# A graph network on one core: 46 of 832 gathered columns per pass move from GpSimd to ScalarE, VectorE and SyncE

## The chip, the core and the metric

The kernel runs on one core of a Trainium2 chip. The metric is the device time of one execution in microseconds (us), lower is better. The engines are called as in the profile: PE (TensorE), DVE (VectorE), ACT (ScalarE), POOL (GpSimd), SP (SyncE); PEld is TensorE's loading of weights, and SPq, ACTq are DMA issues from the queues of SP and ACT.

## What is computed

A graph has 6,250 nodes with 128 features each and 106,250 edges (`src`, `dst`, sorted by `dst`). Four blocks follow each other, each added to `x`:

```python
h = relu(layernorm(x)); x = x + L0(h)   # GCN: out[d] = sum over edges of dinv[s]*dinv[d]*H[s]
h = relu(layernorm(x)); x = x + L1(h)   # filter from edge_attr: sum of h[s] * W(edge)
h = relu(layernorm(x)); x = x + L2(h)   # 4 EdgeConv layers: max over edges of theta(x[s] - x[d]) + phi(x[d])
h = relu(layernorm(x)); x = x + L3(h)   # 2 GCN layers
```

In each layer every edge needs the row of its source node, and each node the sum or maximum over its edges.

## The kernel before

The edges are padded to 128 x 832: partition p holds 832 neighbouring edges, so column t is one edge of each of the 128 partitions. L0, the four layers of L2 and the two of L3 each run one **pass** over the 832 columns (function `passing`), seven passes in all. L1 has a loop of its own, which the change doesn't touch.

Before a pass a table with a row of 128 numbers for each node has been written to DRAM (`table`) from a copy in SBUF (`TBL`). A block of the program ends there, and all engines meet. In the pass, five engines work on a ring `RING_T` of 64 columns (4 chunks of 16, `RING = 4`, `WIDE = 16`):

- POOL (`pool_part`, L973) issues one indirect DMA for each column t: 128 rows of `table`, picked by the 128 node numbers `INDEX[:, t]`, land in the ring's slot t % 64. Before chunk c it waits until chunk c - 4 has been stored (`stored`).
- DVE (`dve_part`, L1007) runs along the column axis: value(t) = value(t - 1) * keep + row(t) for sums, or max(value(t - 1) + reset, row(t)), where keep or reset tell whether the edge has the same `dst` as the one before. Each step reads the one before from PSUM (`CHAINED`, a ring of `PSUM_COLS = 32` columns) and the row from the ring. It waits once for each group of 4 columns (a **quad**) until their gathers have landed (`landed`), and until ACT has lifted old quads out of PSUM (`lifted`).
- ACT (`act_part`, L1025) copies each quad of running values from PSUM back into the ring's slots.
- SP (`sp_part`, L1040) stores each chunk of 16 columns to `run_rows` in DRAM. In the first pass it also clears a chunk of `fill_rows` (L1051) for each one.
- PE does nothing in a pass until its end.

After column 831 the runs that go over partitions are joined, POOL gathers for each node the row at which its run ends (`run_ends`, L832, from `run_rows`), DVE, ACT and PE compute the layer's dense part and the next table, and SP writes that to DRAM (`store_table`). `X` in SBUF (`XF`) holds the residual stream.

Of the kernel before, what the change touches and what calls it, by code (L numbers as in the profile page):

```python
# [17 lines left out]
P = 128  # L18
# [27 lines left out]
PSUM_COLS = 32  # L46
# [26 lines left out]
def gnn_kernel(nc, x, src, dst, edge_attr, edge_weight, w0, b0, gamma, beta, w_in2f, w_f1, b_f1,  # L73
               w_f2, b_f2, w_o1, b_o1, w_o2, b_o2, theta_w, theta_b, phi_w, phi_b, w1, b1, w2, b2, out):
    f32, i32, u32, bf16 = mybir.dt.float32, mybir.dt.int32, mybir.dt.uint32, mybir.dt.bfloat16
    ALU = mybir.AluOpType
# [3 lines left out]
    with ctx:  # L80
# [37 lines left out]
        acc_dram = [dram(f"acc{k}", (N_PAD + P, F)) for k in range(ACCS)]  # L118
        run_view = run_rows[0:E_PAD, :].rearrange("(p t) f -> p (t f)", t=T)
# [25 lines left out]
        neutral = sb("neutral", [2, F])  # L145
# [66 lines left out]
        ATT = sb("ATT", [KA, 4, P])  # L212
        GH = FT[:, :, 0:QUAD * P]
# [11 lines left out]
        RING_T = WORK[:, :].rearrange("p (t f) -> p t f", f=F)  # L225

# [29 lines left out]
        acc_in = [sem(f"acc_in{i}") for i in range(2)]  # L256
        spread, compared = sem("spread"), sem("compared")
# [23 lines left out]
        class Total:  # L281

            gathers = 0
# [32 lines left out]
        with nc.Block() as block:  # L316
# [19 lines left out]
            @block.vector  # L336
            def _(dve):
                dve.memset(X[:, NT - 1, :], 0.0).then_inc(consts, 1)
                dve.memset(zeros[:], 0.0)
                dve.memset(neutral[:], -BIG)  # L340
# [56 lines left out]
        with nc.Block() as block:  # L397
# [124 lines left out]
            .rearrange("p (t e) -> p t e", e=BLOCK)  # L522
        splits = [range(0, NT * 3 // 4), range(NT * 3 // 4, NT)]
# [55 lines left out]
        def store_table(sp):  # L579
            for g in range(NG):  # L580
                sp.wait_ge(table_ready, g + 1)
                sp.dma_start(group_rows(table, g), TBL[:, gsl(g), :]).then_inc(table_out, 16)

        with nc.Block() as block:
            @block.vector
            def _(dve):
# [8 lines left out]
                                  ALU.is_equal).then_inc(hot, 1)  # L595
                st.did(dve.tensor_copy(node, iota_i[:, 0:NT]))
# [13 lines left out]
                st.did(dve.memset(CHAIN[:], 0.0))  # L610
                st.join()
# [72 lines left out]
            def _(pe):  # L684
# [16 lines left out]
                pe.wait_ge(cp_done, 1)  # L701
                nc.tensor.matmul(bank(7)[:, 0:NT], upper[:], deg[:], start=True, stop=True)
# [26 lines left out]
                pe.wait_ge(src_sb, 2 * TB)  # L729
                for j in range(QUAD):  # L730
                    nc.tensor.transpose(bank(0)[0:KA, j * F:(j + 1) * F], WB[:, j, :], ident[:])
# [112 lines left out]
        def update(block, index, base, post, norm_x, weights, finish, before, scatter=False):  # L844
# [36 lines left out]
            def _(dve):  # L881
                st = Steps(dve, order_v)
                before["dve"](dve, st)

# [60 lines left out]
            @block.sync  # L945
            def _(sp):
                before["sp"](sp)
                store_table(sp)
                sp.wait_ge(table_out, 16 * NG)

        def passing(maximum, pbase, fill=False):
# [4 lines left out]
            base = total.gathers  # L956
# [8 lines left out]
            quads = -(-(T - DIRECT) // QUAD)  # L965

            def pool_part(pool):
# [24 lines left out]
            def dve_part(dve, st):  # L992
# [4 lines left out]
                def arrived(t):  # L997
                    dve.wait_ge(landed[t // QUAD % len(landed)], base + 16 * QUAD * (t // SPAN + 1))

                for t in range(T):  # L1000
                    if t % QUAD == 0:
                        wait(dve, lifted, t // QUAD - PSUM_COLS // QUAD + 1)
                        arrived(t)
# [24 lines left out]
            def pe_part(pe):  # L1028
                pe.wait_ge(reduced, T)
# [6 lines left out]
            def sp_part(sp):  # L1036
# [6 lines left out]

                if fill:
                    sp.wait_ge(blanked, 1)
                for c in range(COUNT):
# [5 lines left out]
                    for first, n in parts if c == LAST else [(0, WIDE)]:  # L1052
# [5 lines left out]
                        store(c, first, n)  # L1058
                wait(sp, patched, pbase + 16)
# [11 lines left out]
        def layer(maximum, index, post, norm_x, weights, finish, scatter=False):  # L1071

            before = passing(maximum, total.patches, scatter)
            base = list(total.rows)
            with nc.Block() as block:
                update(block, index, base, post, norm_x, weights, finish, before, scatter)
            clear()
            total.gathers += 16 * QUAD * ROUNDS
# [54 lines left out]
        layer(False, idx_sum, post_gcn(None), True, [WT[:, 1, :]], (None, plain_rows), scatter=True)  # L1133
# [265 lines left out]
        with nc.Block() as block:  # L1399
            @block.sync  # L1400
            def _(sp):
                def table_rows(g):
                    sp.wait_ge(table_ready, g + 1)
                    sp.dma_start(group_rows(table, g), TBL[:, gsl(g), :]).then_inc(table_out, 16)
# [10 lines left out]
                sp.wait_ge(table_out, 16 * NG)  # L1415

# [102 lines left out]
        layer(True, idx_max, post_edgeconv(True), True, [W12[:, 0, :]], (gcn_rows, None))  # L1519
# [5 lines left out]
        last = passing(False, total.patches)  # L1525
        base = list(total.rows)
        with nc.Block() as block:
# [9 lines left out]
            def _(dve):  # L1537
                st = Steps(dve, order_v)
                last["dve"](dve, st)
                for g in range(NG):  # L1540
# [50 lines left out]
```

## Time and profile before

| | |
|---|---|
| time, median of 3 runs | 9799.5 us (9797.51 to 9799.77) |
| the profiled execution: its own time, and its span | 9787.61 us, 9785.9 us |
| POOL busy | 7281.9 us (74% of the span), 7137 instructions |
| DVE, ACT, PE busy | 3219.7 (33%), 1395.7 (14%), 1649.3 us (17%) |
| DMA engines in the passes | about 0.34 busy (104 GB/s); 0.46 in the first |

The profile's span runs from the first to the last instruction. A busy share is an average over unlike stages: the passes and L1 have different limits, so what counts for the change is the stretch of a pass.

### The profile page before, as it was taken

Reading aid. Unit: us, or ns where it says so; the run is one execution under the profiler, and the core shown is the slowest. Engines: PE = TensorE matmul, PEld = TensorE weight load, DVE = VectorE, ACT = ScalarE, POOL = GpSimd, SP = SyncE. Lnnn points to the kernel's source line nnn. Section 1 sums busy time; section 2 is a strip of 40 time slices with the busy share of each in tenths; the row PEclk is TensorE's granted clock in tenths of the full one; section 3 lists DMA queues with packets and bytes.
Section 4 is the critical chain, followed back from the end, with each engine's and each line's share of the span. In section 5 each row is a group of like instructions: output and inputs, shape, how many; then the busy total and the mean of one; then the engine's idle time right before and its main releaser. Section 6 shows DMA issues by size and latency. Waiting matters only on the chain. (4 is left out here: it accounts for less than half of the span.)

```text
span 9785.9 us, 51629 instructions
## 1 busy us (share of the span) xinstructions
PE 1649.3 (17%) x9025; PEld 1446.4 (15%) x9025; DVE 3219.7 (33%) x10505; ACT 1395.7 (14%) x2873; POOL 7281.9 (74%) x7137
## 2 busy tenths in 40 slices
PE   2000058888862000100001000010001000010000
PEld 1000047777752000100001000010001000010000
DVE  4222344444433222322223222232223222232223
ACT  2111121111113111111111111111111111111110
POOL 5777778888874777777777777777777777777777
PEclk6555566777766555555555555555555555555555
DMA  6444445555543333333333333333333333333333
GB/s 230 156 156 159 152 82 76 78 78 76 76 76 103 104 104 107 110 104 104 104 105 108 108 104 104 116 97 108 105 104 108 104 104 108 104 106 105 104 104 112
DMA packets 467444, 1065.07 MB, mean 109 GB/s; under 512 B 156535, under 2 KB 276193, under 8 KB 412587
## 3 DMA queue, kind: packets, MB, share of 16 engines
q0 software_dynamic: 320736, 464.07, 22.2%
q1 hardware_dynamic: 143480, 597.45, 16.6%
q14 instruction: 265, 2.16, 0.1%
q10 hardware_dynamic: 2940, 1.00, 0.1%
q8 instruction: 23, 0.38, 0.0%
HBM read 517.80 MB, written 552.72 MB: 109 GB/s over the span
## 5 line engine op out<-in xcount | busy, mean ns | idle before, releaser
L973 POOL DMA_INDIRECT WORK<-table,S x5824 | 5495.2, 944 | 1988.2 <-issue 1772.8
L1007 DVE SCALAR_TENSOR_TENSOR psum<-psum,RESET,WORK 128x128 f32<-128x128 f32 x3320 | 1191.1, 359 | 2972.7 <-DMA WORK<-table,S 2883.6
L1025 ACT COPY WORK<-psum 128x512 f32<-128x512 f32 (+1 forms) x1456 | 850.6, 584 | 6466.6 <-DVE psum L1007 6465.3
L1007 DVE SCALAR_TENSOR_TENSOR psum<-psum,KEEP,WORK 128x128 f32<-128x128 f32 x2490 | 893.3, 359 | 2227.2 <-DMA WORK<-table,S 2153.7
L1155 POOL DMA_INDIRECT acc<-TOT,stage x832 | 1300.5, 1563 | 271.6 <-issue 197.3
L1031 PE MATMUL psum<-ident,WORK 128*128 128x128 f32 x7 | 3.1, 447 | 7319.1 <-ACT WORK L1025 7319.1
L1031 PEld LDWEIGHTS psum<-ident,WORK 128*128 128x128 f32 x7 | 1.3, 182 | 7320.3 <-DVE WORK L1007 7320.3
L1360 DVE SCALAR_TENSOR_TENSOR BASE<-psum,WEIGHT,BASE 128x128 f32<-128x128 f32 x832 | 234.3, 344 | 759.8 <-PE psum L1230 759.8
L1229 PE MATMUL psum<-WF2G,FT 128*128 128x128 f32 x1664 | 419.1, 344 | 0.0
L1230 PE MATMUL psum<-W21Q,ATT 81*128 81x128 f32 x1664 | 415.8, 341 | 0.0
L1240 PE MATMUL psum<-BASE 128*128 128x128 f32 x1664 | 321.3, 355 | 278.2 <-ACT TOT L1289 217.2
L1229 PEld LDWEIGHTS psum<-WF2G,FT 128*128 128x128 f32 x1664 | 349.2, 259 | 0.0
L1230 PEld LDWEIGHTS psum<-W21Q,ATT 81*128 81x128 f32 x1664 | 346.3, 257 | 0.0
L1218 PE MATMUL psum<-ATT,W1Q 81*128 81x128 f32 x1664 | 333.1, 362 | 0.0
L1240 PEld LDWEIGHTS psum<-BASE 128*128 128x128 f32 x1664 | 288.1, 261 | 303.6 <-DVE BASE L1340 176.8
L1334 DVE SCALAR_TENSOR_TENSOR BASE<-BASE,KEEP,WORK 128x128 f32<-128x128 f32 x832 | 290.0, 349 | 109.9 <-issue 66.2
L1289 ACT COPY TOT<-psum 128x512 f32<-128x512 f32 x208 | 121.7, 585 | 1248.8 <-DMA acc<-TOT,stage 1244.6
L1218 PEld LDWEIGHTS psum<-ATT,W1Q 81*128 81x128 f32 x1664 | 282.9, 257 | 66.4 <-issue 65.6
L1340 DVE SCALAR_TENSOR_TENSOR BASE<-psum,SRCF,lower 128x128 f32<-128x128 f32 x832 | 287.5, 345 | 1.6
L832 POOL DMA_INDIRECT NR<-run_rows,idx_max x196 | 203.0, 1035 | 85.3 <-issue 58.5
L832 POOL DMA_INDIRECT NR<-run_rows,idx_sum x147 | 161.0, 1096 | 65.8 <-issue 42.4
L842 DVE TENSOR_TENSOR NR<-NR,WORK 128x768 f32<-128x768 f32 (+2 forms) x63 | 56.0, 889 | 292.6 <-DMA WORK<-carry_rows 100.0
(243 smaller groups left out, 2052.8 us busy)
## 6 DMA issues: line engine op xcount, KB each, us to landing
run_rows<-WORK SPq DMA_DIRECT2D x357, 1024.0 KB, 4.0
WORK<-table,S POOLq DMA_INDIRECT x5824, 2.5
fill_rows<-BASE SPq DMA_DIRECT2D x52, 1024.0 KB, 6.9
WORK<-fill_rows SPq DMA_DIRECT2D x104, 512.0 KB, 3.6
table<-TF SPq DMA_DIRECT2D x56, 384.0 KB
WORK<-carry_rows SPq DMA_DIRECT2D x49, 384.0 KB, 6.5
acc<-TOT,stage POOLq DMA_INDIRECT x832, 3.4
acc<-Z SPq DMA_DIRECT2D x12, 1024.0 KB
```

Of the source, the lines that this page charges most:

```text
L832: pool.indirect_dma_start(NR[:, g % 2, t, :], None, run_rows, table_row(run_rows, index[:, k:k + 1])).then_inc(rows_landed[g % 2], 16)
L973: pool.indirect_dma_start(RING_T[:, b * WIDE + k, :], None, table, table_row(table, INDEX[:, t:t + 1]))\
L1007: dve.scalar_tensor_tensor(out, before, scale[:, t:t + 1], RING_T[:, t % SPAN, :], op0, op1)\
L1025: act.copy(RING_T[:, t % SPAN:t % SPAN + n, :], CHAINED[:, t % PSUM_COLS:t % PSUM_COLS + n, :])\
L1155: pool.indirect_dma_start(acc_dram[a], bass.IndirectOffsetOnAxis(stage[:, h, j % HALF:j % HALF + 1].bitcast(u32), 0), TOT[:, j // QUAD % 2 ...
L1218: m = nc.tensor.matmul(bank(2 + q % 2)[:, j * P:(j + 1) * P], W1Q[:, j, :], ATT[:, q % 4, :], start=True, stop=True)
L1229: nc.tensor.matmul(o, GH[:, q % 2, j * P:(j + 1) * P], WF2G[:], start=True, stop=False)
L1230: m = nc.tensor.matmul(o, ATT[:, q % 4, :], W21Q[:, j, :], start=False, stop=True)
L1240: m = nc.tensor.matmul(bank(1)[:, j * F:(j + 1) * F], SAME[:, q % 4, j, :], MSG[:, q % 2, j, :], start=True, stop=True)
L1334: dve.scalar_tensor_tensor(HX[:, s, :], HX[:, s - 1 if s else 2 * QUAD - 1, :], KEEP[:, ds(t, 1)], FILL[:, h, k, :], ALU.mult, ALU.add)\
L1340: dve.scalar_tensor_tensor(SAME[:, q % 4, j, :], bank(6 + q % 2)[:, j * P:(j + 1) * P], SRCF[:, ds(t, 1)], lower[:], ALU.is_equal, ALU.mul ...
L1360: dve.scalar_tensor_tensor(MSG[:, q % 2, j, :], bank(4 + q % 2)[:, j * F:(j + 1) * F], WEIGHT[:, ds(n * QUAD + j, 1)], HX[:, q % 2 * QUAD ...
```

## The change

In each of the seven passes POOL leaves out 46 fixed columns, the list `AWAY`: 23 go to ACT (`BY_ACT`, columns 60, 92, ... 764), 11 to DVE (`BY_DVE`, 108, 172, ... 748) and 12 to SP (`BY_SP`, 84, 148, ... 788). 786 gathers are left.

- **A transposed table.** At the pass's start PE transposes the 49 tiles of `TBL`, and ACT copies them in 13 pieces from PSUM into `XF`, which then holds feature f of node n at partition f (`TT`). `X` has to leave `XF` meanwhile: SP writes it to a new DRAM tensor `x_park` beside the table's groups (at the end of L1, and of the last layer of L2), and loads it back in a pass's last chunks, after chunk 48 of 52 (`unpark`; in L0 `reload` reads the input again).
- **A picked column.** For each of its 128 edges ACT or DVE copies one column of `TT` (128 partitions x 4 bytes, as uint8, at an offset that stands in a register) into column e of `PICKED`. The register comes from `ROWB`, an SBUF table of byte offsets made once, 32 numbers by one load instruction (`row_offsets`). ACT does 16 edges in each quad, from ten quads before the column's quad on; DVE does 2 edges ahead of each step, for 64 steps. PE then transposes `PICKED` into PSUM, and ACT copies it into the ring's slot (`homed`), two quads ahead of the column's own.
- **A fetched column.** SP issues one DMA for each of the 128 edges, 512 bytes from `table` into one partition of the ring's slot; 64 after the store of chunk c - 4 and 64 after that of chunk c - 3, where c is the column's chunk.
- The chain's ring in PSUM shrinks from 32 to 24 columns, since banks 6 and 7 now serve the transposes. `ROWB` costs 46 small DVE operations and one PE transpose in the set-up stage.

```diff
-PSUM_COLS = 32
+PSUM_COLS = 24
+BY_ACT = [t for t in range(60, 772, 32)]
+BY_DVE = [t for t in range(108, 772, 64)]
+BY_SP = [t for t in range(84, 800, 64)]
+FROM_TT = sorted(BY_ACT + BY_DVE)
+AWAY = BY_ACT + BY_DVE + BY_SP
+EDGES = 16
+X_BLOCK = 48
+STEP_EDGES = 2
...
+        def park(sp, g):
+            sp.dma_start(group_rows(x_park, g), X[:, gsl(g), :]).then_inc(x_parked, 16)
+
+        def unpark(sp):
+            sp.dma_start(XF[:, :], x_park.rearrange("(p t) f -> p (t f)", p=P)).then_inc(x_back, 16)
...
+                for k, (t, size) in enumerate([(t, 4) for t in BY_ACT + BY_DVE] + [(t, 4 * F) for t in BY_SP]):
+                    i = dve.tensor_single_scalar(AWAY_F[:, k:k + 1], SRCF[:, t:t + 1], float(size), ALU.mult)
...
+        def row_offsets(engine, k, first, n, size=4):
+
+            return nc.values_load_multi_w_load_instructions(
+                ROWB[k:k + 1, first:first + n], engines=[engine], min_val=0, max_val=(N_PAD - 1) * size,
...
                     for k in range(WIDE):
                         t = c * WIDE + k
+                        if t in AWAY:
+                            continue
...
+                def pick_edges(t):
+                    for j, col in enumerate(BY_DVE):
+                        first = (t - (col - P // STEP_EDGES - 2 * QUAD)) * STEP_EDGES
...
+                        if first % 32 == 0:
+                            held_rows["dve"] = row_offsets(mybir.EngineType.DVE, len(BY_ACT) + j, first, 32)
+                        for e in range(first, first + STEP_EDGES):
+                            i = dve.tensor_copy(PICKED[:, s, e:e + 1].bitcast(u8),
+                                                TT[:, ds(held_rows["dve"][e % 32], 4)])
...
+                    pick_edges(t)
+                    if t in BY_SP:
+                        j = BY_SP.index(t)
+                        dve.wait_ge(fetched[j % 2], 16 * P * (j // 2 + 1))
+                    if t in FROM_TT:
+                        dve.wait_ge(homed, FROM_TT.index(t) + 1)
...
+                for q, (t, n) in enumerate(tt_quads):
+                    act.wait_ge(tt_turned, q + 1)
+                    act.copy(TT_TILES[:, t:t + n, :],
+                             bank(6 + q % 2)[:, 0:n * P].rearrange("f (t p) -> f t p", p=P)).then_inc(tt_copied, 1)
+                wait(act, tt_copied, len(tt_quads))
                 for q in range(quads):
+                    pick_edges(q)
+                    for j, col in enumerate(FROM_TT):
+                        if q == col // QUAD - 2:
+                            c = col // WIDE
+                            act.wait_ge(off_turned, j + 1)
+                            wait(act, stored[c % RING], c // RING * 16)
+                            act.copy(RING_T[:, col % SPAN, :], bank(6 + j % 2)[:, 0:P]).then_inc(homed, 1)
...
+                def fetch(after):
+
+                    for j, col in enumerate(BY_SP):
+                        c = col // WIDE
+                        k = after - max(c - RING, -1)
+                        parts_of = ((0, 64), (64, 64)) if c >= RING else ((0, 128),)
...
+                        for a in range(first, first + n, 32):
+                            rows = row_offsets(mybir.EngineType.SP, len(BY_ACT) + len(BY_DVE) + j, a, 32, 4 * F)
+                            for e in range(32):
+                                sp.dma_start(RING_T[a + e:a + e + 1, col % SPAN, :].bitcast(u8),
+                                             flat_table[:, ds(rows[e], 4 * F)]).then_inc(fetched[j % 2], 16)
```

How the instructions stand, by the built programs (line numbers of the changed kernel are higher than those of before). POOL at the start of the first pass, before, then now; WORK is the ring, S holds the node numbers:

```order
L973 DMA WORK<-table,S 128x128 x64
L973 DMA WORK<-table,S 128x128 [waits stored0]
L973 DMA WORK<-table,S 128x128 x15
L973 DMA WORK<-table,S 128x128 [waits stored1]
L973 DMA WORK<-table,S 128x128 x15
```

```order
L1035 DMA WORK<-table,S 128x128 x63
L1035 DMA WORK<-table,S 128x128 [waits stored0]
L1035 DMA WORK<-table,S 128x128 x15
L1035 DMA WORK<-table,S 128x128 [waits stored1]
L1035 DMA WORK<-table,S 128x128 x13
```

The first 64 columns lose column 60, and the chunk of columns 80 to 95 loses 84 and 92; the waits stay where they were.

ACT from the start of the first pass, before, then now; XF is the transposed table, FE the picked columns, ROWB the offsets:

```order
L903 UNCONDITIONAL_BRANCH [waits barrier_Pool_Activation_PE_DVE_SP_release]
L1025 COPY WORK<-psum 128x512 [waits reduced] x207
L1025 COPY WORK<-psum 128x256 [waits reduced]
L556 ACTIVATE norm<-norm 128x6 [waits var_ready]
L560 ACTIVATE FE<-XF,norm 128x128 [waits norm_ready]
```

```order
L1121 COPY XF<-psum 128x4x128 [waits tt_turned] x12
L1121 COPY XF<-psum 128x128 [waits tt_turned]
L1134 COPY WORK<-psum 128x512 [waits reduced,tt_copied]
L1134 COPY WORK<-psum 128x512 [waits reduced] x4
L999 TENSOR_LOAD ROWB
L1114 REGISTER_ALU
L1114 COPY FE<-XF 128x4
```

The last two rows then stand 16 times before the next copy of a quad (L1134), and a TENSOR_LOAD ahead of every second such set, for 184 quads in a row.

SP in the first pass's second and third chunks, before, then now:

```order
L1051 DMA fill_rows<-BASE 128x2048 [waits lifted]
L1040 DMA run_rows<-WORK 128x2048 [waits lifted]
L1051 DMA fill_rows<-BASE 128x2048 [waits lifted]
L1040 DMA run_rows<-WORK 128x2048 [waits lifted]
L1051 DMA fill_rows<-BASE 128x2048 [waits lifted]
```

```order
L1195 DMA fill_rows<-BASE 128x2048 [waits lifted]
L1166 DMA run_rows<-WORK 128x2048 [waits lifted]
L999 TENSOR_LOAD ROWB [waits stored1]
L1184 DMA WORK<-table 1x512 x32
L999 TENSOR_LOAD ROWB
L1184 DMA WORK<-table 1x512 x32
L1195 DMA fill_rows<-BASE 128x2048 [waits lifted]
```

Between two stores 64 fetches of 1 x 512 bytes now stand, behind two loads of 32 offsets, in two of every four chunks.

## Rows read from the trace of the kernel before

**Rows 1.** Page, part 1: busy us, share of the span, instructions.

```profile
PE 1649.3 (17%) x9025; PEld 1446.4 (15%) x9025; DVE 3219.7 (33%) x10505; ACT 1395.7 (14%) x2873; POOL 7281.9 (74%) x7137
```

**Rows 2.** Page, part 4: shares of the chain that ended last, by engine.

```profile
POOL 8%; issue 3%; DMA 0%; DVE 0%; ACT 0%; SPq 0%; POOLq 0%; DVEq 0%
```

**Rows 3.** Page, part 5: groups; busy us, mean ns, idle before and what ended it.

```profile
L973 POOL DMA_INDIRECT WORK<-table,S x5824 | 5495.2, 944 | 1988.2 <-issue 1772.8
L1007 DVE SCALAR_TENSOR_TENSOR psum<-psum,RESET,WORK 128x128 f32<-128x128 f32 x3320 | 1191.1, 359 | 2972.7 <-DMA WORK<-table,S 2883.6
L1025 ACT COPY WORK<-psum 128x512 f32<-128x512 f32 (+1 forms) x1456 | 850.6, 584 | 6466.6 <-DVE psum L1007 6465.3
```

**Rows 4.** Timeline inside a pass: start us, length us, what [idle before].

```profile
5050.46 0.94 POOL L973 DMA_INDIRECT WORK<-table,S  x1 [0.30 <-issue]
5050.53 1.54 DVE L1007 SCALAR_TENSOR_TENSOR psum<-psum,RESET,WORK 128x128 f32<-128x128 f32 x4 [3.37 <-DMA WORK<-table,S]
5050.93 0.58 ACT L1025 COPY WORK<-psum 128x512 f32<-128x512 f32 x1 [4.33 <-DVE psum L1007]
5051.71 0.94 POOL L973 DMA_INDIRECT WORK<-table,S  x1 [0.30 <-issue]
...
5056.64 0.32 SPq L1040 DMA_DIRECT2D run_rows<-WORK  x1
```

**Rows 5.** Line 973 alone: ns min/median/max, first and last start.

```profile
L973 POOL DMA_INDIRECT WORK<-table,S x5824: 940/944/1012, 129.0 to 9694.8; - x195
```

**Rows 6.** Timeline of ACT in the set-up stages: short operations.

```profile
18.51 0.30 ACT L423 ACTIVATE WF2L<-psum 128x128 f32<-128x128 f32 x1
18.66 0.30 ACT L425 COPY WO<-psum 128x128 f32<-128x128 f32 x1
...
26.62 0.23 ACT L435 ACTIVATE cols<-cols 128x1 f32<-128x1 f32 x1
```

**Rows 7.** Groups by form: one ACT copy at two sizes.

```profile
L576 ACT COPY FT<-psum 128x512 f32<-128x512 f32 x64 | 37.5, 586 | 192.9 <-PE psum L567 192.8
...
L576 ACT COPY FT<-psum 128x256 f32<-128x256 f32 x64 | 24.3, 379 | 4.4 <-PE psum L567 4.3
```

**Rows 8.** Timeline of SP and ACT queues: DMA issues of one or two rows.

```profile
31.45 0.24 SPq L791 DMA_DIRECT2D run_rows<-Z  x1
...
1506.42 0.26 SPq L1183 DMA_DIRECT2D S<-src_rows  x1
...
8.39 0.57 ACTq L375 DMA_DIRECT2D rowb<-in_L_gnn_b_f  x1
```

**Rows 9.** Timeline of DVE in L1's loop, where registers set the addresses.

```profile
1502.74 1.12 DVE L1360 SCALAR_TENSOR_TENSOR BASE<-psum,WEIGHT,BASE 128x128 f32<-128x128 f32 x4
1503.78 0.15 DVE L1350 SCALAR_TENSOR_TENSOR pick<-rank,SCAT 128x4 f32<-128x4 f32 x1
```

**Rows 10.** Timelines at three places: POOL gathers beside DVE work in SBUF alone.

```profile
9717.67 0.96 DVE L1545 TENSOR_TENSOR NR<-NR,dinv 128x768 f32<-128x768 f32 x1
9717.76 1.68 POOL L832 DMA_INDIRECT NR<-run_rows,idx_sum  x1 [0.30 <-issue]
...
4085.87 0.56 DVE L1393 TENSOR_SCALAR FE<-NR 128x768 f32<-128x768 f32 x1
4085.97 1.28 POOL L832 DMA_INDIRECT NR<-run_rows,idx_max  x1 [0.30 <-issue]
...
43.53 0.23 DVE L542 TENSOR_SCALAR norm<-mv 128x6 f32<-128x6 f32 x1
...
43.56 0.94 POOL L780 DMA_INDIRECT NR<-dst_blocks,idx_first  x1 [0.31 <-issue]
```

**Rows 11.** Groups by form: PE's transposes of 128 x 128.

```profile
L567 PE MATMUL psum<-ident,FE 128*128 128x128 f32 x392 | 80.3, 357 | 265.2 <-ACT FE L560 144.9 <-DVE FE L1393 80.7 <-DVE FE L1092 39.4
```

**Rows 12.** DMA issues by line: count, KB each, median us to landing.

```profile
run_rows<-WORK SPq DMA_DIRECT2D x357, 1024.0 KB, 4.0
...
run_rows<-WORK SPq DMA_DIRECT2D x7, 128.0 KB, 2.3
```

More of the change, by code:

```diff
@@ L883, in _ @@
                 before["dve"](dve, st)
+                wait(dve, x_back, 16 * x_loads)
                 def front(g):
@@ L947, in _, with passing @@
                 before["sp"](sp)
-                store_table(sp)
+                store_table(sp, x_loads == 1)
                 sp.wait_ge(table_out, 16 * NG)
-        def passing(maximum, pbase, fill=False):
-            base = total.gathers
+                wait(sp, x_parked, 16 * NG if x_loads == 1 else 0)
+        def row_offsets(engine, k, first, n, size=4):
+            return nc.values_load_multi_w_load_instructions(
+                ROWB[k:k + 1, first:first + n], engines=[engine], min_val=0, max_val=(N_PAD - 1) * size,
+                skip_runtime_bounds_check_because="the offsets are made of node numbers below N_PAD")[1]
+        def passing(maximum, pbase, fill=False, x_from=None):
+            gathered = list(total.gathers)
+            arrival = {}
+            for t in range(T):
+                i = t // QUAD % len(landed)
+                gathered[i] += 0 if t in AWAY else 16
+                arrival[t // QUAD] = gathered[i]
+            total.gathers = gathered
             scale = RESET if maximum else KEEP
@@ L1028, in pe_part @@
             def pe_part(pe):
+                for q, (t, n) in enumerate(tt_quads):
+                    wait(pe, tt_copied, q - 1)
+                    for k in range(n):
+                        m = nc.tensor.transpose(bank(6 + q % 2)[:, k * P:(k + 1) * P], TBL[:, t + k, :], ident[:])
+                    m.then_inc(tt_turned, 1)
+                wait(pe, tt_copied, len(tt_quads))
+                for j, col in enumerate(FROM_TT):
+                    wait(pe, homed, j - 1)
+                    if col in BY_ACT:
+                        k = BY_ACT.index(col)
+                        s = k % 2
+                        pe.wait_ge(built_a, k + 1)
+                    else:
+                        k = BY_DVE.index(col)
+                        s = 2 + k % 2
+                        pe.wait_ge(built_v, k + 1)
+                    nc.tensor.transpose(bank(6 + j % 2)[:, 0:P], PICKED[:, s, :], ident[:]).then_inc(off_turned, 1)
                 pe.wait_ge(reduced, T)
@@ L1042, in store @@
                         .then_inc(stored[b], 16)
+                def fetch(after):
[3 more added lines that the diff above has]
+                        parts_of = ((0, 64), (64, 64)) if c >= RING else ((0, 128),)
+                        if not 0 <= k < len(parts_of):
+                            continue
+                        first, n = parts_of[k]
+                        if k == 0:
+                            wait(sp, stored[c % RING], c // RING * 16)
+                        for a in range(first, first + n, 32):
[3 more added lines that the diff above has]
+                                             flat_table[:, ds(rows[e], 4 * F)]).then_inc(fetched[j % 2], 16)
                 if fill:
                     sp.wait_ge(blanked, 1)
+                fetch(-1)
                 for c in range(COUNT):
@@ L1058, in sp_part @@
                         store(c, first, n)
+                    fetch(c)
+                    if x_from is not None and c == X_BLOCK:
+                        wait(sp, off_turned, len(FROM_TT))
+                        wait(sp, tt_copied, len(tt_quads))
+                        x_from(sp)
                 wait(sp, patched, pbase + 16)
```

81 lines of the change are left out of this document (66 added, 15 removed).

## The prediction

> **What bounds the kernel now.** The page's busy shares come first: POOL works 74% of the span, no other engine a third [rows 1]. The chain that ended last says that this matters: it reaches back over the last pass only, since all engines meet between passes, and of its 11% of the span POOL holds 8 and "issue" 3, DMA and DVE nothing [rows 2]. The groups then name the line: 5824 gathers (7 passes of 832), 5495.2 us busy, and 1772.8 us between them put down to issue, not to a wait [rows 3]. So one gather costs (5495.2 + 1772.8) / 5824 = 1.248 us, and a pass 832 x 1.248 = 1038 us. The timeline inside a pass shows the beat, 5050.46 to 5051.71 [rows 4], and line 973 alone how even it is: 940 to 1012 ns, median 944 [rows 5]. The others follow it. DVE's 2972.7 us of idle time in the maximum passes end almost wholly with a gather's landing, and ACT's with DVE [rows 3]; a quad (four gathers, 4.99 us) takes DVE 1.54 us and ACT 0.58 us, and SP has one store of 0.32 us to issue for each chunk of 20 us [rows 4].
>
> **What is removed.** 46 x 7 = 322 gathers leave, each with its gap: 322 x 1.248 = 402 us. Nothing else stands on POOL's path in a pass: its only wait is for a chunk stored 64 columns ago, about 80 us, and a chunk is stored soon after DVE has used it. A pass becomes 786 x 1.248 = 981 us, and a quad 4.72 us on average. That is the gain if four other engines keep up with 4.72 us a quad, and if their work leaves the beat alone. Queued behind a late engine are: behind ACT the lifting of quads, so DVE, the stores and in the end POOL; behind SP's fetches the next chunk's store.
>
> **ACT.** In 184 of 208 quads it does 16 picks beside its copy of 0.585 us, and 34 copies into the ring a pass. Two sizes of one ACT copy give 0.81 ns an element and 0.17 us besides [rows 7], so such a copy of 128 elements takes 0.275 us, 0.05 us a quad. The quad costs ACT 16p + 0.635 us, where p is a pick with its share of loading registers. A copy at a register's address does not occur on ACT. From below: operations of 128 elements without a wait between them start 0.15 us apart [rows 6], of which 124 elements are 0.10, so 0.05 us. From above: a lone operation on one element, 0.23 us [rows 6]. Picks stand back to back, but read SBUF and follow a register instruction each; I take 0.15. The load of 32 registers does not occur either: from below nothing, from above a trip to memory and back, 2.3 us as for a small DMA [rows 12], or 0.07 a pick; I take 1 us, 0.03 a pick. So p = 0.18 (0.05 to 0.30), and a quad 3.5 us of 4.72: hidden. ACT becomes the bound at p = 0.255.
>
> A rule of the Trainium skill speaks against this: "Runtime: NRT & Kernel Launch", section Instruction fetch mechanics, says that a TENSOR_LOAD costs about 200 ns for each register, even many at once. It says so of loads from HBM, and no run here shows one from SBUF. By it a load of 32 is an estimated 6.4 us and a quad of ACT (6.4 + 32 x 0.15 + 1.27) / 2 = 6.2 us instead of 3.5.
>
> **DVE.** Eight picks a quad. Operations of 128 elements at a register's address follow each other every (1.12 - 0.34) / 3 = 0.26 us, and one of 4 elements takes 0.15 us [rows 9]. 1.54 + 8 x 0.26, with a quarter of a load of 2.3 us, is 4.2 us; by 0.15 it is 2.9. It fits at either end.
>
> **SP.** In 64 columns, now 75.5 us, 128 fetches, four loads, four stores. Issues of one or two rows take 0.24 us, 0.26 us at a register's address, and at most 0.57 us [rows 8]. I take 0.35: 45 us, and with 1.3 for the stores, 4 for the loads and 4 for the wait until a store has landed [rows 12] 54 of 75.5. It is the bound from 0.52 on. The second half of a fetch is out 49 us after the store that frees the slot, and DVE wants the column after 52 columns, 61 us.
>
> **The beat itself.** The trace shows one way to disturb a gather. One that starts while DVE runs an operation wholly in SBUF lasts longer by about what is left of it: 1.68 us beside an operation of 0.96 us, 1.28 us beside one of 0.56 us [rows 10]. Both fit one wait about 0.13 us after the gather's start (9718.63 - 0.74 and 4086.43 - 0.34). The third pair, 128 x 6 elements, shows no delay: 0.94 us, though 0.07 us of DVE's 0.23 were left [rows 10]. DVE's chain steps, with PSUM in them, do nothing of the kind in 5824 gathers [rows 5]. The picks are in SBUF alone. If each counts for its whole 0.15 us, eight in 4.72 us meet a quarter of the gathers with 0.075 us left: 0.019 us a gather, and 11 x 64 columns, less their 39 of the 46, are 665 gathers a pass: 4655 x 0.019 = 88 us. From below it is nothing, as in the third pair. I take a quarter of it, 22 us, since 128 x 4 is nearest to that pair; the upper end, half of these gathers delayed by a whole pick, is 349 us.
>
> The Trainium skill's "VectorE: DVE Perf Modes", section What auto-detection actually checks, says that a one-source operation within SBUF over an even count reads through two ports, whatever its size; by it the picks count in full, 88 us instead of 22 us, and the sum would end 66 us higher. The pair without delay is of that kind too, so the trace agrees only for the long operations.
>
> **The rest.** The transposed table takes 49 transposes of 0.357 us [rows 11] and 13 copies of 0.586 us [rows 7], end to end 25 us. The first to want ACT is DVE at column 24, 30 us after the first gather, and POOL only at column 64, at 80 us. Without that cover it would cost 25 us a pass. The 24 columns of PSUM are six quads, where ACT runs one behind. Loading X back is 3.2 MB; even at the 104 GB/s of a whole pass (table of the profile) 31 us, and from chunk 48 on some 57 us are left. Parking puts one small DMA ahead of the last table group at two stage ends: nothing to 2.3 us each [rows 12], together 2 us. The 46 small operations of the set-up stand on DVE, which the others wait for there: 46 x 0.15 = 7 us [rows 9].
>
> **The sum:** -402 + 22 + 7 + 2 = -371 us. Against the profiled execution's own 9787.6 us (span 9785.9 and 1.7 around it) that is 9417 us. The median of the runs is 11.9 us above that execution, so on its scale the forecast is **9429 us**, 3.8% less; I say 9430. A measurement of this kernel tells about 0.2% (20 us) from no change.
>
> **Rivals.**
> - *DVE's picks hold up the gathers more.* A gather is delayed by 0.04 us, as if picks and gathers kept meeting; that can be, since both start when a gather lands. 4655 x 0.04 = 186 us instead of 22: 9594 us. At 0.085 us a gather the whole gain would be gone.
> - *ACT becomes the bound.* With p = 0.30, the upper end, a quad takes 5.44 us and a pass 184 x 5.44 + 24 x 4.72 = 1114 us, 75 more than now: +526 us, 10,330 us. Up to p = 0.255 nothing is lost, and at 0.274 (5.03 us a quad) all gain. For it: picks are many (2944 a pass) and unlike any row. Against it: ACT idles over 4.3 us a quad [rows 4].
> - *A load fetches its 32 registers one after the other,* and ACT's sequencer stands still meanwhile. If each costs as much as the cheapest issue, 0.24 us [rows 8], a load takes 7.7 us, two quads of ACT 7.7 + 4.8 + 1.27 = 13.8, a pass 184 x 6.9 + 113 = 1383 us: +2410 us, 12,210 us. **It ends on the other side** from 0.125 us a register on. For it: no row shows a load. Against it: it is one instruction.
>
> The Trainium skill's "Runtime: NRT & Kernel Launch" (Instruction fetch mechanics) would make this rival an estimated 11,360 us, at 0.2 us a register.
>
> - *SP becomes the bound.* At 0.57 us a fetch 64 columns take 82 us, 6.7 more than POOL's, 12 times a pass: +563 on the forecast, about 9990 us.
> - *POOL doesn't gain what it sheds,* because a new wait stands in its way. The order shows the gathers gone and the old waits where they were, so only a late store can do it, which is one of the cases above.
>
> **How the numbers follow.** The forecast has 0.60, DVE's picks 0.14, ACT as the bound 0.06, the loads 0.12, SP 0.04, something unnamed (a wait in the new handshakes) 0.04. The range starts at 9390 us, just under 9799.5 - 402 = 9398, where nothing is lost. Up to 9780 it takes in the forecast, DVE's picks to their upper end (9756) and the milder halves of ACT and SP, together about 0.8; the loads stay outside. Faster by over 0.2% are the first two and those milder halves, 0.78; within 0.2% 0.03; slower 0.19.
>
> **What would show it.** Right: in a pass 786 gathers of 944 ns with 0.30 us between them and a pass of about 981 us; ACT's waits still end with DVE, DVE's with a landing; a store every 19 us. DVE's picks show in gathers above 944 ns in columns 36 to 739. If ACT is the bound, POOL waits for the stores, DVE for ACT's lifting, and ACT for nothing; long holes between ACT's groups of 32 picks would be the loads. If SP is, stores come late and DVE waits for fetches. The prediction is wrong if a pass takes over 1000 us.

## The result and the profile after

The changed kernel takes **9438.2 us** (median of 4 runs, 9432.4 to 9444.1) against 9798.5 of the kernel before beside it: a ratio of 0.963, interval 0.962 to 0.965. The forecast was 9430. The profiled execution took 9444.1 us, its span 9442.3, so the span fell by 343.6 us, where the sum had 371.

Parts 1 and 5 of the page of the changed kernel, which answer to [rows 1] and [rows 3]: busy us, share, instructions; then groups with busy us, mean ns, idle before and what ended it.

```profile
PE 1819.4 (19%) x9607; PEld 1531.1 (16%) x9607; DVE 3654.1 (39%) x20408; ACT 3485.0 (37%) x23810; POOL 6987.7 (74%) x6815
...
L1035 POOL DMA_INDIRECT WORK<-table,S x5502 | 5194.3, 944 | 1923.2 <-issue 1689.0
L1071 DVE COPY FE<-XF 128x4 uint8 x9856 | 1311.1, 190 | 3271.9 <-issue 1824.8
L1114 ACT COPY FE<-XF 128x4 uint8 x20608 | 2101.3, 191 | 1104.6 <-issue 1092.0
L1134 ACT COPY WORK<-psum 128x512 f32<-128x512 f32 (+1 forms) x1456 | 846.3, 581 | 2874.1 <-DVE psum L1089 2864.6
```

The 322 gathers are gone, a gather still takes 944 ns, and one costs (5194.3 + 1689.0 - 16.6) / 5502 = 1.248 us as before; the 16.6 us are one hole that stands under issue, at the start of the sixth pass. ScalarE took on 2101 us of picks, yet the idle time ahead of its lifting copies still ends with VectorE: 2864.6 us, where it was 6465.3 [rows 3]. Over the whole span the slack was spent, not overdrawn.

The gathers alone, for [rows 5]: ns min/median/max; then what ended POOL's idle time before them (us, times).

```profile
L1035 POOL DMA_INDIRECT WORK<-table,S x5502: 938/945/1012, 130.5 to 9351.4; - x197
...
  issue: 1689.0, 5488
...
  DMA run_rows<-WORK: 31.5, 8
```

The last row is new: POOL waited 8 times for a chunk to be stored. All eight lie in the first pass. Read from the first gather's start to the last one's end, in us:

| kernel | gathers, pass 1 / 2 to 7 | pass 1 | passes 2 to 7 |
|---|---|---|---|
| before | 832 / 832 | 1038.2 | 1038.3 |
| changed | 786 / 786 | **1010.3** | 981.3 |

Passes 2 to 7 took what 786 gathers cost, 57.0 us less each; the first gained only 27.9. Its **tail**, from the last gather to the first one of `run_ends`, grew as well, from 6.74 to 17.14 us; in the other passes it stayed at 6.6 to 6.8. The first pass alone also writes 1 MB of fill rows for each chunk of 16 columns, on SP's queue, behind which the fetches stand. The waits of the first pass (engine, tile and line, what for: us in total, times, longest) show who was late:

```profile
DVE psum L1089 <- DMA WORK<-table: 194.8, 11, 22.4
DVE psum L1089 <- ACT WORK L1131: 129.1, 30, 8.5
```

VectorE waited 11 times for a fetched column; in the six other passes together 5 times, 13.7 us. SP's queue in a later pass, and then in the first, has the beat of this (start us, length us, what, how many):

```profile
4508.72 0.32 SPq L1166 DMA_DIRECT2D run_rows<-WORK  x1
4514.94 23.32 SPq L1184 DMA_DIRECT2D WORK<-table  x64
4538.31 0.36 SPq L1166 DMA_DIRECT2D run_rows<-WORK  x1
4542.84 23.19 SPq L1184 DMA_DIRECT2D WORK<-table  x64
4566.09 17.98 SPq L1166 DMA_DIRECT2D run_rows<-WORK  x3
4590.00 23.30 SPq L1184 DMA_DIRECT2D WORK<-table  x64
```

```profile
500.31 0.32 SPq L1166 DMA_DIRECT2D run_rows<-WORK  x1
507.24 23.19 SPq L1184 DMA_DIRECT2D WORK<-table  x64
...
537.70 23.21 SPq L1184 DMA_DIRECT2D WORK<-table  x64
560.96 0.38 SPq L1195 DMA_DIRECT2D fill_rows<-BASE  x1
561.39 0.42 SPq L1166 DMA_DIRECT2D run_rows<-WORK  x1
561.85 0.91 SPq L1195 DMA_DIRECT2D fill_rows<-BASE  x1
562.81 1.28 SPq L1166 DMA_DIRECT2D run_rows<-WORK  x1
564.13 1.28 SPq L1195 DMA_DIRECT2D fill_rows<-BASE  x1
579.24 0.32 SPq L1166 DMA_DIRECT2D run_rows<-WORK  x1
585.44 4.51 SPq L1184 DMA_DIRECT2D WORK<-table  x14
```

From fetch to fetch it is 75.1 us in the later pass (POOL's pace) and 78.2 in the first. Behind the second half, five writes of 1 MB that SP owed go out within 3.2 us (560.96 to 564.13). What fills the 18 us between 561 and 579 stands in the timelines of ScalarE and VectorE (in brackets idle time and what ended it):

```profile
562.29 0.59 ACT L1134 COPY WORK<-psum 128x512 f32<-128x512 f32 x1 [21.12 <-DVE psum L1089]
569.94 1.62 ACT L1114 COPY FE<-XF 128x4 uint8 x16 [7.06 <-issue]
571.47 0.26 ACT L1131 COPY WORK<-psum 128x128 f32<-128x128 f32 x1
...
576.90 1.83 ACT L1114 COPY FE<-XF 128x4 uint8 x16 [2.70 <-issue]
578.63 0.57 ACT L1134 COPY WORK<-psum 128x512 f32<-128x512 f32 x1
```

```profile
561.90 0.36 DVE L1089 SCALAR_TENSOR_TENSOR psum<-psum,KEEP,WORK 128x128 f32<-128x128 f32 x1 [19.30 <-DMA WORK<-table]
...
571.76 0.36 DVE L1089 SCALAR_TENSOR_TENSOR psum<-psum,KEEP,WORK 128x128 f32<-128x128 f32 x1 [6.33 <-ACT WORK L1131]
```

The fetched column frees VectorE at 561.90. ScalarE then stands 7.06 us at a load of 32 offsets, the trace's 7.54 us beginning at 562.30, before it can pick, bring a column home and let VectorE go on (6.33 us); one more load of 3.98 us follows, and only at 578.63 does it begin to lift the last columns of the chunk. Its store goes out at 579.24, and when that has landed, the next fetch begins. It is a loop: fetch, VectorE, ScalarE with its loads, store, fetch. Long loads belong to this pass: ScalarE's 92 loads took 306 us in it, 38 of them over 2.5 us, and in each other pass 199 to 202 us, 10 of them over 2.5.

### The profile page after: what moved, and what is told of

Same layout as the page of the kernel before. It is cut to its first block and busy times, and to the rows that moved or that the text cites. A ratio compares the mean times of both kernels' runs of the same rounds, so it can differ in the third digit from the quotient of the medians.

```text
span 9442.3 us, 137452 instructions
## 1 busy us (share of the span) xinstructions
PE 1819.4 (19%) x9607; PEld 1531.1 (16%) x9607; DVE 3654.1 (39%) x20408; ACT 3485.0 (37%) x23810; POOL 6987.7 (74%) x6815
## 3 DMA queue, kind: packets, MB, share of 16 engines
q1 hardware_dynamic: 169557, 619.06, 17.8%
## 5 line engine op out<-in xcount | busy, mean ns | idle before, releaser
L1035 POOL DMA_INDIRECT WORK<-table,S x5502 | 5194.3, 944 | 1923.2 <-issue 1689.0
L1071 DVE COPY FE<-XF 128x4 uint8 x9856 | 1311.1, 190 | 3271.9 <-issue 1824.8
L1114 ACT COPY FE<-XF 128x4 uint8 x20608 | 2101.3, 191 | 1104.6 <-issue 1092.0
L1134 ACT COPY WORK<-psum 128x512 f32<-128x512 f32 (+1 forms) x1456 | 846.3, 581 | 2874.1 <-DVE psum L1089 2864.6
L1154 PE MATMUL psum<-ident,FE 128*128 128x128 f32 x238 | 106.5, 447 | 6110.0 <-ACT FE L1114 4714.0
L1154 PEld LDWEIGHTS psum<-ident,FE 128*128 128x128 f32 x238 | 43.3, 182 | 6172.5 <-issue 5903.0
```

The costliest lines, as they stand in the source:

```text
L1071: i = dve.tensor_copy(PICKED[:, s, e:e + 1].bitcast(u8), TT[:, ds(held_rows["dve"][e % 32], 4)])
L1114: i = act.copy(PICKED[:, j % 2, e:e + 1].bitcast(u8), TT[:, ds(held_rows["act"][e % 32], 4)])
L1134: act.copy(RING_T[:, t % SPAN:t % SPAN + n, :], CHAINED[:, t % PSUM_COLS:t % PSUM_COLS + n, :])\
```

## The experiments

Each was timed beside runs of the kernel before; ratios are to these. Passes in us:

| kernel | ratio (95%) | pass 1 | passes 2 to 7 |
|---|---|---|---|
| no_sp_first | 0.961 (0.959 to 0.963) | 995.9 | 981.1 |
| fill_act | 0.963 (0.962 to 0.965) | 1011.2 | 981.1 |
| load16 | 0.963 (0.961 to 0.965) | 1008.2 | 981.1 |
| act_loads_once | 0.960 (0.959 to 0.962) | 982.9 | 982.9 |
| act_alone | 0.980 (0.978 to 0.981) | 1009.5 | 1009.6 |
| dve_alone | 0.991 (0.989 to 0.992) | 1024.6 | 1024.6 |
| sp_48 | 0.995 (0.993 to 0.996) | 1130.8 | 1015 |
| act_30 | 0.955 (0.953 to 0.957) | 987.1 | 972.4 |
| dve_22 | 0.952 (0.950 to 0.953) | 982.2 | 967.4 |
| combo | 0.945 (0.944 to 0.947) | 973.6 | 958.8 |

**no_sp_first**: in the first pass SP's columns go back to POOL.

```diff
+            by_sp = [] if fill else BY_SP
+            away = BY_ACT + BY_DVE + by_sp
...
-                    for j, col in enumerate(BY_SP):
+                    for j, col in enumerate(by_sp):
```

> In the first pass alone SyncE's 12 columns go back to GpSimd (798 gathers there instead of 786); passes 2 to 7 are as in the changed kernel. Theory A (the first pass lost 29 us because SyncE issues both the row fetches and the 1 MB fill writes, so fetched rows land behind the fills): without the fetches the first pass runs at GpSimd's pace, 798 x 1.2485 = 996 us instead of 1010, and with it some of the 10 us that its tail lost comes back: 9424 us, down to 9414. Rival B (the fills' bytes, or ScalarE's and TensorE's part of the change, slow the first pass whoever fetches): the first pass keeps its 79 us per 64 columns or takes 12 gathers more, 1010 to 1025 us, and the time is 9438 to 9453 us.

Measured 9412.9 us and a first pass of 995.9: theory A's number to the microsecond, with 12 more gathers 14 us shorter; whether its reason holds, the next run tells. The tail is 8.24 us now, against 17.14 in the changed kernel and 6.74 before. So it takes the fetches to hold up the first pass, and its tail.

**fill_act**: ScalarE's queue issues the fills.

```diff
+                if fill:
+                    act.wait_ge(blanked, 1)
...
+                    if fill and q % (WIDE // QUAD) == 0:
+                        for h in range(WIDE // HALF):
+                            a = (q * QUAD + h * HALF) * F
+                            act.dma_start(fill_view[:, a:a + HALF * F], blank).then_inc(zeroed[(a // HALF // F) % 2], 16)
...
-                            sp.dma_start(fill_view[:, a:a + HALF * F], blank).then_inc(zeroed[(a // HALF // F) % 2], 16)
```

> In the first pass the fill writes (two for each 16 columns) are issued by ScalarE on its own DMA queue instead of SyncE; all the rest is the changed kernel. Theory A (it is SyncE's queue that the fills and the fetches share): the first pass takes 786 x 1.2485 = 981 us instead of 1010, and the tail may fall from 17 to 7 us: 9409 us, down to 9399. Rival B (the bytes of the fills contend in the DMA engines, on whatever queue): the first pass stays near 1010 us and the time near 9438. A second rival (ScalarE is held at issuing the fills, as SyncE is at the reload of X): the first pass grows, over 9450.

Measured 9434.4, first pass 1011.2: theory A fell. (The fills are one write of 1 MB for each 16 columns, not two.) Off SP's queue they cost as much: 64 fetches took 24.8 and 25.9 us (23.2 before), SP's beat was 506.36 to 585.10, 78.7 us, and 36 of ScalarE's 92 loads in this pass still took over 2.5 us. The sharing of one queue was not the cause.

**load16**: offsets are loaded 16 at a time on all three engines.

```diff
-                        if first % 32 == 0:
+                        if first % 16 == 0:
...
-                        for a in range(first, first + n, 32):
+                        for a in range(first, first + n, 16):
```

> Row offsets are loaded into 16 registers at a time instead of 32, on ScalarE, VectorE and SyncE, so twice as many loads. If a load is priced per register (about 60 ns each), one takes 1.0 us and nothing moves: 9438 us. If a load has a fixed price near 2 us, one still takes about 2 us; ScalarE's four columns then go from about 3.1 to 4.1 us of the 4.72 that a span has, SyncE's half column from 23.3 to 27 us, and all of it is still hidden, so the time is 9438 us within 0.2% too, the first pass perhaps 5 us more. The duration of the load tells the two apart, not the time.

Measured 9434.5. The loads by engine (line 999; ns min/median/max), in the changed kernel and here:

```profile
L999 ACTq TENSOR_LOAD <-ROWB x644: 1943/1978/9250, 166.4 to 9257.1; - x161
L999 SPq TENSOR_LOAD <-ROWB x336: 2027/2156/6260, 182.3 to 9289.5; - x168
L999 DVEq TENSOR_LOAD <-ROWB x308: 2097/2198/8998, 182.7 to 9229.2; - x154
```

```profile
L999 ACTq TENSOR_LOAD <-ROWB x1288: 1006/1028/4983, 167.5 to 9253.5; - x184
```

Half the registers, half the time: (1978 - 1028) / 16 = 59 ns a register and 78 ns besides. The maxima are the surprise, nearly 5 times the median; ScalarE's loads still add up to 306 us in the first pass, and it became 2 us shorter, no more.

**act_loads_once**: ScalarE keeps the first 32 offsets for the whole pass; the kernel leaves out all its other loads, so its columns hold the rows of other edges.

```diff
-                        if first % 32 == 0:
+                        if j == 0 and first == 0:
                             held_rows["act"] = row_offsets(mybir.EngineType.Activation, j, first, 32)
```

> ScalarE loads 32 row offsets once in a pass and uses the same 32 for all its columns, so those columns carry the rows of other edges (the part of the result that is changed); every copy, transpose and homing copy is done as before. Theory C (what holds the first pass is a loop: two half fetches on SyncE, then VectorE's and ScalarE's catching up, in which ScalarE's loads took 7.54 and 3.98 us, then the next store and its landing, 78.7 us in all against 75.2 that GpSimd needs): without the loads about 9 us leave the loop, GpSimd sets the pace again, and the first pass takes 981 us, the time 9436 - 29 = 9407 us, or 9397 with the tail. Rival B (the loop is held by the fetches and the landing of transfers alone): the first pass stays within a few us of 1010, the time near 9436. Passes 2 to 7 stay at 981.3 us by both.

The first pass took 982.9 us, to 0.1 us what passes 2 to 7 took in the same execution: theory C. Its time, 9417.1, stands beside a before of 9807.8 on that chip (gathers 946 ns), so the ratio is the comparison: 0.003 lower, 29 us. SP's queue in the first pass of this kernel:

```profile
492.91 23.23 SPq L1184 DMA_DIRECT2D WORK<-table  x64
...
523.38 23.23 SPq L1184 DMA_DIRECT2D WORK<-table  x64
...
559.50 0.32 SPq L1166 DMA_DIRECT2D run_rows<-WORK  x1
568.94 23.17 SPq L1184 DMA_DIRECT2D WORK<-table  x64
```

Fetches and fills stand as before, and from fetch to fetch it is 76.0 us here: the second half is out at 546.6 and the chunk's store at 559.5, 13 us later instead of 18. The usual loads of 2 us are gone here with the long ones, so this run shows that ScalarE's loads are needed for the loss, not by itself that the long ones are.

**act_alone** and **dve_alone**: one engine's columns only.

```diff
-BY_DVE = [t for t in range(108, 772, 64)]
-BY_SP = [t for t in range(84, 800, 64)]
+BY_DVE = []
+BY_SP = []
```

> Only ScalarE's 23 columns leave GpSimd; VectorE's 11 and SyncE's 12 stay there (809 gathers a pass). By the price of a gather alone passes 2 to 7 take 809 x 1.2485 = 1010 us each; the first pass, without fetches, takes the same 1010, and its tail comes back: 9438 + 23 x 1.2485 x 7 - 29 - 10 = 9600 us (9610 without the tail). If VectorE's picks do hold GpSimd's gathers, as the prediction's 22 us say, the interval between gathers falls from 1.2485 to about 1.2445 us here, and by the rival that prices them at 177 us more to about 1.216 (pass 984, 9420 us). If the picks hold nothing, the interval is 1.248 as in the kernel before.

```diff
-BY_ACT = [t for t in range(60, 772, 32)]
-BY_SP = [t for t in range(84, 800, 64)]
+BY_ACT = []
+BY_SP = []
```

> Only VectorE's 11 columns leave GpSimd (821 gathers a pass). Time: 821 x 1.248 = 1024.6 us a pass, 9413 + 7 x 35 x 1.248 - 6 x 0 + 29 = 9720 us with the first pass at GpSimd's pace. With the port term of the prediction (22 us) the interval would be 1.252 us and the time 9740. On the loads: theory D (a load is long only beside a load, or a burst of SyncE's transfers that a fetch has held up) gives loads of 2.1 to 2.5 us throughout, as ScalarE alone had them; rival E (it is VectorE's own loads that are held, by GpSimd's gathers) gives loads of 3 to 6 us here too.

Measured 9595.5 and 9703.6. The sum for the second was miscounted: its 821 gathers are 35 more than 786 in six passes and 23 more than 798 in the first, 233 x 1.248 = 291, so 9413 + 291 = 9704. A gather's beat is 1009.6 / 809 = 1.2480 us with ScalarE's picks alone, 1024.6 / 821 = 1.2480 with VectorE's alone, and was 1038.3 / 832 = 1.2480 before: **VectorE's picks cost the gathers nothing**. And the loads of both kernels, in that order:

```profile
L999 ACTq TENSOR_LOAD <-ROWB x644: 1952/1974/2169, 165.7 to 9407.0; - x161
```

```profile
L999 DVEq TENSOR_LOAD <-ROWB x308: 2097/2104/2364, 185.7 to 9483.2; - x154
```

No long load in either, so not E. But it is not theory D's load beside a load either: in the first pass of no_sp_first, where nothing is fetched, 17 loads took over 2.5 us (up to 5.8), and not one has another load beside it. What they have beside them is a bulk write. Stretches of the first pass: in the changed kernel the load of 7.54 us and a usual one; in no_sp_first a load of 5.69 us; in act_alone a load, then a store and a fill of 1 MB each, then a load (start and end us, length, busy us of PE, PEld, DVE, ACT and POOL with counts, granted clock, DMA share, GB/s):

```profile
562.30:569.84 7.54, 0.00 (x0) 0.00 (x0) 3.12 (x23) 0.58 (x1) 2.28 (x3) 0.50 1.01 403
586.86:588.83 1.97, 0.00 (x0) 0.00 (x0) 1.97 (x16) 1.38 (x11) 1.60 (x2) 0.50 0.26 68
```

```profile
413.62:419.31 5.69, 0.00 (x0) 0.00 (x0) 0.00 (x0) 0.00 (x0) 4.47 (x5) 0.50 0.97 379
```

```profile
404.47:406.43 1.96, 0.00 (x0) 0.00 (x0) 0.77 (x3) 1.29 (x10) 1.35 (x3) 0.50 0.13 33
410.72:416.31 5.59, 0.00 (x0) 0.00 (x0) 0.00 (x0) 0.57 (x6) 4.07 (x6) 0.50 1.00 381
417.94:419.91 1.97, 0.00 (x0) 0.00 (x0) 1.73 (x5) 0.58 (x1) 1.36 (x3) 0.50 0.20 52
```

In the seven passes of the changed kernel the DMA engines were on average 0.92 busy during its 262 loads over 2.5 us (0.62 at the least) and 0.24 during the 1026 others. In act_alone and dve_alone no load ever met a bulk write: the DMA share during a load was at most 0.33 and 0.27. So these two kernels rule out GpSimd's gathers, but not the writes. **A load that meets a write of 1 MB waits**, and the one of 7.54 us suggests that it waits for what was issued ahead of it: three such writes began to go out before it (560.96 to 561.85), which at 403 GB/s are an estimated 7.8 us, to about 569.8, where it ends.

**sp_48**: SP fetches one column in 48, 15 a pass.

```diff
-BY_SP = [t for t in range(84, 800, 64)]
+BY_SP = [t for t in range(84, 800, 48)]
```

> SyncE fetches one column in 48 (15 a pass) instead of one in 64 (12); all the rest is the changed kernel, its first pass too. If SyncE's queue alone counts (47 us of issues and 9 of loads and landings in the 56.2 that 48 columns have), passes 2 to 7 hold about 978 us, and the time is 9420 to 9440 us. Theory C (a loop: the store before a fetch comes only after the column fetched last has been worked off, so the 15 us of catching up and the landing lie in the loop too, 70 to 75 us for each fetched column): passes 2 to 7 take about 15 x 72 + 9 x 1.2 x 4 = 1120 us, the first pass 1190, the time about 10,450 us.

Measured 9754.5, passes 1014 to 1016 and 1130.8: neither number. SP's queue in a later pass:

```profile
4523.33 23.21 SPq L1184 DMA_DIRECT2D WORK<-table  x64
4546.59 0.36 SPq L1166 DMA_DIRECT2D run_rows<-WORK  x1
4551.17 23.14 SPq L1184 DMA_DIRECT2D WORK<-table  x64
4574.36 0.84 SPq L1166 DMA_DIRECT2D run_rows<-WORK  x2
4583.88 23.19 SPq L1184 DMA_DIRECT2D WORK<-table  x64
```

The beat is 60.55 us, all of it SP's own: two halves of 23.2, 4.6 around the middle store, 9.5 for two stores, a landing and a load. POOL needs about 56.5, and waits for stores (392 us, 79 times). Theory C's number was wrong because at this spacing the store ahead of a fetch, two chunks back, doesn't hold the column fetched last; at 64 it does. SP is indeed the bound here, the prediction's fourth rival moved to where it bites.

**act_30** and **dve_22**: more columns for ScalarE or VectorE, both without fetches in the first pass.

```diff
-BY_ACT = [t for t in range(60, 772, 32)]
-BY_DVE = [t for t in range(108, 772, 64)]
-BY_SP = [t for t in range(84, 800, 64)]
-EDGES = 16
+BY_ACT = [t for t in range(60, 772, 24)]
+BY_DVE = [t for t in range(104, 772, 64)]
+BY_SP = [t for t in range(88, 800, 64)]
+EDGES = 32
...
```

> ScalarE takes 30 columns (one in 24, 32 copies in each of four spans of four columns) instead of 23; SyncE and VectorE keep their 12 and 11 at neighbouring places; the first pass is without fetches. A span with copies costs ScalarE 32 x 0.095 + 2.0 + 0.6 = 5.6 us, one without 0.6, on average 4.0 of the 4.6 that four columns have. Theory A (ScalarE has room up to that average): 7 x 7 x 1.248 = 61 us under the 9413 of the kernel without fetches in the first pass, 9352 us. Rival (four spans at 5.6 us are not absorbed by the 24 columns of PSUM, or by the loop through SyncE's fetch): ScalarE or the loop sets the pace, passes 2 to 7 take over 985 us each, and the time is 9440 us or more.

```diff
-BY_DVE = [t for t in range(108, 772, 64)]
-STEP_EDGES = 2
+BY_DVE = [t for t in range(76, 772, 32)]
+STEP_EDGES = 4
...
```

> VectorE takes 22 columns (one in 32, four copies with each column) instead of 11; the first pass is without fetches. Theory (VectorE waits at the port for GpSimd, GpSimd not for VectorE): the interval between gathers stays 1.248 us and 11 columns more leave each pass: passes 2 to 7 take 775 x 1.248 = 967 us, the first 982, the time 9413 - 96 = 9317 us. Rival 1 (the prediction's port term, 22 us in 9856 copies, doubles): 22 us more, 9339 us, with an interval of 1.252. Rival 2 (VectorE becomes the bound, 0.55 to 0.6 us a column and a load of 2.2 to 3.1 in each 8 columns, which is 4.6 us for four): passes near 990 us or above, 9470 us.

Measured 9365.6 and 9331.4 beside the before of 9807.8; the ratios are 0.006 and 0.009 under that of no_sp_first, 59 and 92 us, where 61 and 96 were expected. Beats of 1.248 us in both: POOL still sets the pace, and twice the picks on VectorE cost no gather anything.

**combo**: both together, with EDGES at 32 and STEP_EDGES at 4, without fetches in the first pass.

```diff
...
+BY_ACT = [t for t in range(60, 772, 24)]
+BY_DVE = [t for t in range(72, 772, 32)]
+BY_SP = [t for t in range(88, 800, 64)]
...
```

> ScalarE takes 30 columns, VectorE 22, SyncE 12 (none in the first pass): 768 gathers in passes 2 to 7, 780 in the first. If GpSimd still sets the pace at 1.248 us, the passes take 958.5 and 973.4 us and the time is 9413 - 7 x 18 x 1.248 = 9256 us. Rival (ScalarE, at 4.1 us of the 4.55 that four columns now have, or VectorE, at 3.4 to 4.4, falls behind when a load is long, and the loop through SyncE's fetch becomes the bound): passes over 975 us, the time 9370 us or more.

Measured **9260.2 us**, ratio 0.945, 1.8% under the changed kernel. Page and gathers:

```profile
PE 1874.1 (20%) x9733; PEld 1562.5 (17%) x9733; DVE 4543.4 (49%) x30282; ACT 4157.4 (45%) x30208; POOL 6875.4 (74%) x6701
```

```profile
L1037 POOL DMA_INDIRECT WORK<-table,S x5388: 940/944/1036, 132.8 to 9163.9; - x200
```

POOL has no wait for a store in it (of its idle time 1640.8 us are issue, the rest the passes' starts), so it is still the bound.

## Why the prediction was right, and what was mis-sized

**What is removed** was right: 402 us by the sum, 7 x 57.0 = 399 by passes 2 to 7. act_alone, dve_alone and combo take 809, 821 and 768 gathers and land on 1.248 us for each.

**ACT.** p was taken as 0.18. Sixteen picks take 1.62 us in the timeline, each 0.19 long but (1.62 - 0.19) / 15 = 0.095 apart, where 0.15 was assumed; a load takes 1.98 us where 1 was assumed, 0.062 a pick. So p = 0.157: two errors that nearly cancel. A quad takes 16 x 0.157 + 0.635 = 3.1 us of 4.72, and act_30 shows that the rest can be used.

**The loads** are no rival at their median: 59 ns a register, under the 0.125 us from which the gain would be gone. In the first pass their mean is 306 / 92 = 3.33 us or 0.104 us a register, and there they cost time, not by what they add to ScalarE's quad but by where they stand in the loop. What the Trainium skill's "Runtime: NRT & Kernel Launch" (Instruction fetch mechanics) gives for loads from HBM, about 200 ns a register, does not hold for these from SBUF; that the cost goes by the register does (load16).

**DVE.** The bounds were 2.9 to 4.2 us a quad (by the prediction's own terms the lower one is 1.54 + 8 x 0.15 + 0.575 = 3.3); with 0.40 a step and a quarter of a 2.2 us load for each 8 picks it is 2.2. It has room for twice the picks (dve_22).

**The beat.** The 22 us were nothing. The case of the short pair of [rows 10] was the right one, and its rival at 0.04 us a gather is out. The two-port rule of the Trainium skill's "VectorE: DVE Perf Modes" (What auto-detection actually checks) would have put 88 us here; for operations this short the runs show none of it. Two slips there change nothing: 43 of the 46 columns lie between 36 and 739, not 39, so it would be 661 gathers a pass; and of the two long operations of [rows 10] only the shorter reads one tensor, the other is a TENSOR_TENSOR, so one pair bears on the rule, not two. It is VectorE's picks that vary, 151 to 428 ns.

**SP** is the step that was mis-sized. Issues were right, 64 in 23.2 us with a load, 0.36 each. But around them stand 6.2 us from a store to the first issue and 4.6 from the middle store to the second half, so the second half is out 57.3 us after the store (4508.72 to 4566.03), not 49, and of the 61 us about 4 are left. sp_48 measures SP's own loop at 60.5 us; 54 was the figure, for one store more. In passes 2 to 7 that just fits. **In the first it doesn't**: long loads and slower landings (a chunk's store lands after 6.5 us at the median, 4.3 in a later pass) lift the loop over 75.2 us, and the pass loses 29.0 us, its tail 10.4 more, since the stores that SP owes are behind the reload of X, whose issue holds SP for 17.8 us. The first pass has the sign that the prediction gave for being wrong, a pass over 1000 us (1010.3), and beside it those that it gave for SP (VectorE waits 194.8 us for fetches, stores come late) and for the loads (a hole of 7.06 us between ScalarE's picks). It had "something unnamed (a wait in the new handshakes)"; this is it, with the loads in it, but no rival joined SP and ACT in one loop. That both the fetches and ScalarE's loads are needed for it is shown: without either the pass runs at POOL's pace (no_sp_first, act_loads_once). The fills' part is argued from the passes: 6 and 7 do the same sums with fetches and loads, but no fills, and take 981.3. No run leaves the fills out.

**The rest** was 9 us in the sum and came to about 16: the start 1.5 us, the others in the gaps between passes, above all at the two that park X (at the later one 2.3 to 5.7 us more than before, from kernel to kernel; not followed further).

So -399 + 29.0 + 10.4 + 16 = -344, the measured difference of spans; the sum had -371. The miss is 27 us there: 22 us of delayed gathers that never came stand against 39 of the first pass, for which the sum had no term, and 10 elsewhere. On the medians it is 8 us, since the profiled execution of before was 10 us faster than any of the timed ones and that of the changed kernel the slowest of its four. So the term that makes the gain was right, and that the forecast came within 8 us is in part luck.

**Left open:** what a load shares with a bulk write. That the long loads lie under the writes is read from the traces; no run moves a load onto a write or off it, and none tells a wait for the DMA engines from one for the memory behind them. Why the fetches themselves became slower with the fills on another queue (fill_act) was not followed either.

## What to carry to other kernels

Work shed by the bound engine pays its full price as long as each of the helpers stays under the beat; look for the helper whose output frees its own next input, and add up its whole loop, landings and loads included, not its queue's busy time. A run without a symptom rules a cause out only if the cause was there: act_alone has the writes, but no load under one. Check the stage with extra traffic by itself: here one pass of seven lost half its gain, and the page's averages hide it. Where helpers show slack, give them more until the bound engine first waits: that was worth another 1.8%.

## What was unexpected of the hardware

- A load of row offsets from SBUF into registers costs 59 ns a register (1.03 us for 16, 1.98 for 32), but up to 9.25 us when it meets writes of 1 MB (DMA share 0.92 during the loads over 2.5 us, 0.24 during the others).
- Copies of 128 x 4 bytes at register addresses run 0.19 us each on ScalarE, yet start 0.095 us apart, each after its own 35 ns register instruction.
- 128 x 4 byte copies on VectorE, within SBUF, leave GpSimd's gathers at 944 ns even at 16 in a quad.
- A fetch of one row of 512 bytes at a register's address takes SP's queue 228 ns, and 64 with a load 23.2 us; with fills on another queue up to 26.4 us.
- The transposed-table copies from PSUM, 128 x 512 with a scattered output, took 1069 ns instead of the 586 of [rows 7]; they lie under the first gathers.
